# Tensor product of a graph network: the scan's flags and the turn's frames in a PSUM bank, one bank for the sums

### What does this kernel compute?

```python
src, dst = edge_index
R = relu(weight[:, None] @ w1 + b1) @ w2 + b2        # 384 radial weights an edge
Y = spherical_harmonics(edge_attr_3)                 # of the edge's direction, l = 0, 1, 2
Fj = features[src]                                   # 8 scalars and 8 vectors of 3
for i, (mo, lo) in enumerate([(8, 0), (8, 1)]):
    for j, (mi, li) in enumerate([(8, 0), (8, 1)]):
        for k, lf in enumerate(range(abs(lo - li), lo + li + 1)):
            acc += NORM[i] * einsum('euv,ef,evi,ofi->euo', Rb[..., k], Yf, Fb, W3J[lo, lf, li])
out = zeros.at[dst].add(msg)                         # sum over the edges of a node
```

### What does the change do?

A PSUM bank `psF` now holds the flags `same_c` and two pieces of frames, `turn_frame[0]` for the rotation back and `turn_frame[1]` for the rotation. ScalarE copies both from the SBUF tile `frame` at the start of each pack and gives `frame` free. The sums have a single PSUM bank, so each sum waits until the one before it has been copied out, and ScalarE copies the first half's sum within the same pack.

```diff
--- before.py
+++ after.py
@@ -912,8 +912,10 @@
         zrow = sb("zrow4", [1, D])
         ident = k["ident"]
         psR = pb("psR", [P, 2, TRI, 512])
-        psS = pb("psS", [P, SPP, 512])
-        same_c = sb("same_c4", [P, VU, P1])
+        psS = pb("psS", [P, 512])
+        psF = pb("psF", [P, 512])
+        same_c = psF[:, 0:VU * P1].rearrange("p (c t) -> p c t", t=P1)
+        turn_frame = [psF[:, VU * P1 + n * 9 * PACK:VU * P1 + (n + 1) * 9 * PACK].rearrange("p (t c) -> p t c", c=9) for n in range(2)]
 
         w_loaded, zrow_set, rows_set = sem("w_loaded4"), sem("zrow_set4"), sem("rows_set")
         scales_steps, scales_back = sem("scales_steps"), sem("scales_back")
@@ -925,6 +927,7 @@
         ops_copied, turned_ready, turned_copied, ops_free, flags_ready, red_free, scanned, run_copied = (sem(n) for n in (
             "ops_copied", "turned_ready", "turned_copied", "ops_free", "flags_ready4", "red_free", "scanned", "run_copied"))
         seeded, vec_done, pack_begun = sem("seeded"), sem("vec_done4"), sem("pack_begun")
+        frames_ready = sem("frames_ready4")
 
         with nc.Block(no_gpsimd_drain=True) as block:
 
@@ -1003,8 +1006,8 @@
                 def sums(i, s):
 
                     r, q = s % 2, i * (2 * SPP) + s
-                    into = psS[:, s % SPP, 0:GC].rearrange("p (t c) -> p t c", c=COLS)
-                    pe.wait_ge(sum_free, q + 1)
+                    into = psS[:, 0:GC].rearrange("p (t c) -> p t c", c=COLS)
+                    pe.wait_ge(sum_free, q + 2)
                     pe.wait_ge(prod_done, q * (3 * GROUPS) + 3 * GROUPS + 6)
                     order = [j for j in range(FOLDS[s], JC) if not JC // 2 <= j < JC // 2 + FOLDS[s]]
                     for n, j in enumerate(order):
@@ -1016,9 +1019,9 @@
 
 
                 pe.wait_ge(scales_steps, 1)
-                nc.tensor.matmul(psS[0:1, 0, 0:P], tops[:, :], ident[:, :], start=True, stop=True).then_inc(scales_back, 1)
+                nc.tensor.matmul(psS[0:1, 0:P], tops[:, :], ident[:, :], start=True, stop=True).then_inc(scales_back, 1)
                 pe.wait_ge(scales_steps, 2)
-                nc.tensor.matmul(psS[:, 0, 0:3], ones_row[:, :], scales0[:, 1:4], start=True, stop=True).then_inc(scales_back, 1)
+                nc.tensor.matmul(psS[:, 0:3], ones_row[:, :], scales0[:, 1:4], start=True, stop=True).then_inc(scales_back, 1)
                 pe.wait_ge(scales_steps, 3)
                 radial(0, 0)
                 radial(0, 1)
@@ -1040,6 +1043,18 @@
 
                 sources = a["src"].rearrange("(p s) -> p s", s=SLOTS)
 
+                def frames(i, j, begun, more):
+
+                    for n, at, wanted in ((0, j - 1, begun), (1, j + 1, more)):
+                        if wanted:
+                            if n == 1 and at % PACKS == 0:
+                                act.wait_ge(frame_here[at // PACKS % 2], i * 16 + at // TURN * 16 + 16)
+                            slots = at % PACKS * PACK
+                            nc.scalar.activation(turn_frame[n], frame[at // PACKS % 2][:, slots:slots + PACK, :], ACT.Copy).then_inc(frames_ready, 1)
+                    if more and begun and (j - 1) % PACKS == PACKS - 1:
+                        act.wait_ge(frames_ready, i * (2 * TURN) + 2 * j + 1)
+                        act.sem_inc(frame_free, 1)
+
                 def scalars(i, j):
 
                     act.wait_ge(feat_here[j % PACKS], i * (2 * 16 * PACK) + (j // PACKS + 1) * (16 * PACK))
@@ -1059,7 +1074,7 @@
                         act.wait_ge(red_free, i * TURN + j + 1)
                     act.wait_ge(sum_ready, i * (TURN * SPP) + j * SPP + s + 1)
                     nc.scalar.activation(red[j % 2][:, s * NINE:(s + 1) * NINE, :].rearrange("p t c -> p (t c)"),
-                                         psS[:, s, 0:GC], ACT.Copy, scale=scales[:, 2:3]).then_inc(sum_free, 1)
+                                         psS[:, 0:GC], ACT.Copy, scale=scales[:, 2:3]).then_inc(sum_free, 1)
 
                 def seeds(i, j):
 
@@ -1080,18 +1095,21 @@
                                   out[:, :, :].rearrange("p t c -> p (t c)")).then_inc(stored, 16)
 
                 act.wait_ge(rows_set, 1)
+                act.wait_ge(frame_here[0], 16)
                 scalars(0, 0)
                 turned(0, 0)
 
                 def body(i, first, last):
                     for j in range(TURN):
                         begun, more = not (first and j == 0), not (last and j == TURN - 1)
+                        frames(i, j, begun, more)
                         if begun:
-                            for s in range(SPP):
-                                evict(i, j - 1, s)
+                            evict(i, j - 1, SPP - 1)
                             seeds(i, j - 1)
                         if not (first and j < 2):
                             store(i, j - 2)
+                        for s in range(SPP - 1):
+                            evict(i, j, s)
                         if more:
                             scalars(i, j + 1)
                         if j % PACKS == PACKS - 1 and not last:
@@ -1100,8 +1118,9 @@
                         if more:
                             turned(i, j + 1)
                 pairs_apart(act, body)
-                for s in range(SPP):
-                    evict(PAIRS - 1, TURN - 1, s)
+                act.wait_ge(scanned, (CHUNKS * PACKS - 1) * SCANS + 1)
+                frames(PAIRS, 0, True, False)
+                evict(PAIRS - 1, TURN - 1, SPP - 1)
                 seeds(PAIRS - 1, TURN - 1)
                 store(PAIRS - 1, TURN - 2)
                 store(PAIRS - 1, TURN - 1)
@@ -1145,8 +1164,8 @@
                 vec.sem_inc(scales_steps, 1)
                 vec.wait_ge(scales_back, 1)
                 at0 = lambda n: tops0[:, n:n + 1]
-                step(v.tensor_reduce(at0(3), psS[0:1, 0, 0:HID], axis=AX.X, op=ALU.max))
-                step(v.tensor_copy(at0(4), psS[0:1, 0, HID:HID + 1]))
+                step(v.tensor_reduce(at0(3), psS[0:1, 0:HID], axis=AX.X, op=ALU.max))
+                step(v.tensor_copy(at0(4), psS[0:1, HID:HID + 1]))
                 step(v.tensor_tensor(at0(4), at0(4), at0(5), ALU.mult))
                 step(v.tensor_tensor(at0(3), at0(3), at0(4), ALU.max))
                 power_of_two(v, step, at0(3))
@@ -1158,7 +1177,7 @@
                 step(v.tensor_tensor(scales0[:, 3:4], scales0[:, 1:2], at0(5), ALU.mult))
                 vec.sem_inc(scales_steps, 1)
                 vec.wait_ge(scales_back, 2)
-                step(v.tensor_copy(scales[:, 1:4], psS[:, 0, 0:3]))
+                step(v.tensor_copy(scales[:, 1:4], psS[:, 0:3]))
                 step(v.tensor_scalar(new[:, 0, :], new[:, 0, :], scales[:, 1:2], None, ALU.mult))
                 step(v.tensor_copy(whigh[:, :], new[:, 0, :]))
                 step(v.tensor_tensor(wlow[0:HID, :], new[0:HID, 0, :], whigh[0:HID, :], ALU.subtract))
@@ -1173,16 +1192,17 @@
                 step(v.tensor_copy(wlow[HID:P, :], piece))
                 vec.sem_inc(scales_steps, 1)
 
-                def rotate(step, i, j):
+                def rotate(step, i, j, at=None):
 
                     f = feat[j % PACKS]
+                    if at is None:
+                        vec.wait_ge(frames_ready, i * (2 * TURN) + 2 * j - 1)
+                        at = turn_frame[1]
                     vec.wait_ge(feat_here[j % PACKS], i * (2 * 16 * PACK) + (j // PACKS + 1) * (16 * PACK))
-                    if j % PACKS == 0:
-                        vec.wait_ge(frame_here[j // PACKS % 2], i * 16 + j // TURN * 16 + 16)
                     for n in range(3):
                         step(v.tensor_tensor(parts[:, :, n, :].rearrange("p t (i u) -> p t i u", i=3),
                                              f[:, :, VU:D].rearrange("p t (i u) -> p t i u", i=3),
-                                             frame_of(j, n).rearrange("p t (i o) -> p t i o", o=1).to_broadcast([P, PACK, 3, VU]), ALU.mult), hold=False)
+                                             at[:, :, n * 3:(n + 1) * 3].rearrange("p t (i o) -> p t i o", o=1).to_broadcast([P, PACK, 3, VU]), ALU.mult), hold=False)
 
                 def operands(step, i, j):
 
@@ -1194,11 +1214,6 @@
                     step(add_up(0), hold=False)
                     step(add_up(1), hold=False)
                     add_up(2).then_inc(turned_ready, 1)
-
-                def frame_of(j, n):
-
-                    at = j % PACKS * PACK
-                    return frame[j // PACKS % 2][:, at:at + PACK, n * 3:(n + 1) * 3]
 
                 def products(i, j, s, first):
 
@@ -1228,20 +1243,20 @@
                     vec.wait_ge(prod_done, q * (3 * GROUPS) + 3 * GROUPS + 6)
                     v.tensor_tensor(prod[r][:, :, 0:FOLDS[s], :], prod[r][:, :, 0:FOLDS[s], :], prod[r][:, :, JC // 2:JC // 2 + FOLDS[s], :], ALU.add).then_inc(prod_ready, 1)
 
-                def rotate_back(step, i, j):
+                def rotate_back(step, i, j, ending):
 
```

(14 more changed lines are left out.)

### Where does the old version spend its time?

How to read it: one execution, slowest core, us unless ns; L and a number is a source line. 1 busy time by engine, 2 the same in 40 slices (tenths; PEclk the granted TensorE clock), 3 DMA queues, 4 the chain that set the end, 5 groups by cost and what they waited for, 6 DMA issues and landing times. The chain is left out here.

```text
span 8655.7 us, 65301 instructions
## 1 busy us (share of the span) xinstructions
PE 3584.6 (41%) x15884; PEld 2444.0 (28%) x15884; DVE 5469.2 (63%) x8641; ACT 1869.2 (22%) x2288; POOL 6496.9 (75%) x6677
## 2 busy tenths in 40 slices
PE   1000000000000000000058888888888888888882
PEld 0000000000000000000035556555555555555551
DVE  4244433444334443344369989989999999999993
ACT  0133322333223332233101111111111111111110
POOL 7777777777777777777667777777777777777775
PEclk6555555555555555555579999999999999999996
DMA  7344444444444444444222222222222222222221
GB/s 301 91 108 113 113 123 111 108 113 114 124 109 108 113 115 124 108 108 113 63 56 68 67 70 67 66 66 68 67 71 66 68 69 68 66 67 66 70 66 29
DMA packets 417112, 797.23 MB, mean 92 GB/s; under 512 B 166622, under 2 KB 244174, under 8 KB 404798
## 3 DMA queue, kind: packets, MB, share of 16 engines
q1 hardware_dynamic: 152488, 491.52, 19.5%
q0 software_dynamic: 213216, 166.16, 10.7%
q10 hardware_dynamic: 51126, 136.22, 4.1%
HBM read 499.75 MB, written 293.61 MB: 92 GB/s over the span
## 5 line engine op out<-in xcount | busy, mean ns | idle before, releaser
L984 POOL DMA_INDIRECT feat<-scratch_h,src x3132 | 3129.6, 999 | 974.5 <-issue 954.1
L534 POOL DMA_INDIRECT kv<-scratch_kv,src_i x3132 | 2964.8, 947 | 959.4 <-issue 959.4
L1220 DVE TENSOR_TENSOR prod<-psR,ops 128x384 f32<-128x384 f32 (+1 forms) x3132 | 1912.9, 681 | 112.5 <-PE psR L1000 39.8
L1011 PE MATMUL psS<-prod,ident 128*128 128x288 f32 x7656 | 1967.0, 414 | 0.0
L798 PE MATMUL psA<-ident,tail 128*36 128x128 f32 x3 | 0.8, 414 | 3932.5 <-DVEq L823 3932.5
L1011 PEld LDWEIGHTS psS<-prod,ident 128*128 128x128 f32 x7656 | 1491.6, 196 | 412.5 <-issue 11.4
L999 PE MATMUL psR<-whigh,stack 128*128 128x384 f16 x3132 | 1069.0, 342 | 578.5 <-DVE prod L1220 568.5
L798 PEld LDWEIGHTS psA<-ident,tail 128*36 128x36 f32 x3 | 0.3, 128 | 3932.7 <-DVEq L823 3932.6
L688 DVE TENSOR_TENSOR qk<-psQ,kv 128x1728 f32<-128x1728 f32 x58 | 113.5, 1957 | 1558.6 <-DMA kv<-scratch_kv,src_i 1558.6
L1000 PE MATMUL psR<-wlow,capped 128*128 128x384 f16 x3132 | 1067.3, 342 | 0.0
L1047 ACT ACTIVATE ops<-feat 128x144 f32<-128x144 f32 x174 | 56.2, 323 | 2631.5 <-DMA feat<-scratch_h,src 2631.5
(11 more groups left out here) (253 smaller groups left out, 4189.6 us busy)
## 6 DMA issues: line engine op xcount, KB each, us to landing
w_row<-in_wT SPq DMA_DIRECT2D x232, 432.0 KB, 7.9
stack<-scratch_hid SPq DMA_DIRECT2D x174, 576.0 KB
scratch_state<-out ACTq DMA_DIRECT2D x58, 1080.0 KB
kv<-scratch_kv,src_i POOLq DMA_INDIRECT x3132
qin<-scratch_qexp SPq DMA_DIRECT2D x58, 864.0 KB, 8.6
scratch_hid<-high SPq DMA_DIRECT2D x232, 216.0 KB, 3.1
scratch_hid<-low SPq DMA_DIRECT2D x232, 216.0 KB, 3.7
feat<-scratch_h,src POOLq DMA_INDIRECT x3132
```

The costliest lines, as they stand in the source:

```text
L534: nc.gpsimd.indirect_dma_start(kv[b][:, t, :], None, a["kv"], bass.IndirectOffsetOnAxis(ap=src_i[b][:, t:t + 1].bitcast(U32), axis=0)).the ...
L984: nc.gpsimd.indirect_dma_start(feat[h][:, t, :], None, a["h2"], bass.IndirectOffsetOnAxis(ap=src_i[b][:, h * PACK + t:h * PACK + t + 1].bi ...
L1011: nc.tensor.matmul(into, ident[:, :], prod[r][:, :, j, :], start=(n == 0), stop=False)
L1220: v.tensor_tensor(to[:, :, :, lo:lo + n], psR[:, g % 2, :, frm:frm + n * JC].rearrange("p t (j u) -> p t j u", j=JC), ops[j % 2][:, ts, x ...
```

### How long did it take before?

| | |
|---|---|
| median of 3 runs | 8659.73 us (8656.59 to 8665.82) |
| profiled execution, its own time | 8657.77 us |
| profiled execution, span | 8655.7 us |
| busy: PE / DVE / ACT / POOL | 3584.6 / 5469.2 / 1869.2 / 6496.9 us |
| gathers of the tensor product (L984), POOL | 3132, 3129.6 us busy, 999 ns each |
| VectorE multiplications with frames: L1183, L1235 | 286.7 and 287.7 us busy |

### Faster or slower?

Run time stayed within half a per cent, down by 0.3%.

| | before | after |
|---|---|---|
| median of 12 runs each | 8660.03 us | 8635.33 us |
| ratio, 95% interval | | 0.997 [0.9961, 0.9979] |
| gathers of the tensor product, busy | 3129.6 us, 999 ns each | 3104.4 us, 991 ns each |
| last gather starts at | 8481.3 us | 8455.6 us |

What follows compares the result with a forecast made beforehand. The prediction took GpSimd's back-to-back gathers as the bound, with VectorE close behind. A pack would take 22.75 us in place of 23.35, over 174 packs -105 us: 8553 us, range 8505 to 8610.

Steps and rivals of the forecast that it cites:

- GpSimd sets the pace: In the tensor product, GpSimd issues 3132 row gathers back to back, 0.94 us each at best, waiting for no engine.
- the rotations lengthen the gathers and a PSUM operand stops it: Multiplications by frames read SBUF alone and lengthen gathers; a PSUM operand frees about 0.3 us each, 0.6 to 0.7 a pack.
- folds and seed additions would cost only 0.2 to 0.3 us a pack: After the change, folds, seed additions and what is left of the scans may still lengthen some gathers by that much.
- VectorE, at 22.5 us a pack, is what caps the gain: A pack's 23.4 us less VectorE's 0.9 us wait for rows leaves 22.5 us, close behind GpSimd.
- the single sum bank costs nothing: A pack's first sum completes at 6020.8, the second begins at 6022.6; idle ScalarE empties a bank in 0.5 us.

### Why was the prediction wrong?

The prediction forecast 8553 us (-105 us), range 8505 to 8610; measured was 8635 us (-25 us). The direction was right, the size was four times too large.

**Main cause of the measured outcome.** GpSimd's gathers of feature rows (18 indirect DMAs in each of 174 packs of edges) set the pace before and after, and the change shortened them by 25 us in all: 3129.6 to 3104.4 us busy, and the kernel went from 8660.0 to 8635.3 us. A gather that starts while VectorE runs an operation with two SBUF inputs is held until that operation is 0.12 to 0.13 us from its end (0.19 us for a scan). Moving frames and flags to PSUM ended this for the two rotations and the scans: 0.77 us a pack, 133 us in 174 packs. But the two folds and the two seed additions kept two SBUF inputs, and now held gathers for 0.85 instead of 0.23 us a pack, which took 107 us back.

**That GpSimd sets the pace: right.** In either kernel 954 of the 974 us that it is idle ahead of the gathers are its own pause between two of them.

**That the rotations lengthen the gathers and a PSUM operand stops it, 0.6 to 0.7 us a pack: right.** They held them for 0.64 us a pack and now not at all; the scans added 0.12 us. The Trainium skill says in "SBUF — State Buffer", section "Who interferes with whom", that a VectorE instruction with two SBUF inputs contends with a GpSimd instruction that reads SBUF, and one with at most one SBUF input, outside the 2-port perf modes, doesn't. The trace agrees: the products, with one operand in PSUM, and the reductions, with one input, held practically none of the gathers that started beside them, and the multiplications stopped holding them when one operand moved. The same section infers that tensor_tensor leaves descriptor generation alone; here indirect gathers, which read their indices from SBUF, were held by it for up to 0.8 us, and the measurement decides.

**That folds and seed additions would cost only 0.2 to 0.3 us a pack: this step failed.** They cost 0.85 us, 147 us over the 174 packs. The sum took what they cost before, and treated the share of each operation as its own. It is not: a gather starts every 1.25 us, the first fold lasts 1.06 us, and whether it catches a start depends on where the gathers stand. Before, the rotation's hold had set them anew in each pack. One pack of the kernel before, VectorE's and GpSimd's rows:

```profile
7006.81 1.64 DVE L1183 TENSOR_TENSOR parts<-feat,frame 128x432 f32<-128x432 f32 x3 [1.09 <-DMA feat<-scratch_h,src]
...
7016.16 1.06 DVE L1229 TENSOR_TENSOR prod<-prod 128x864 f32<-128x864 f32 x1
```

```profile
7006.92 1.31 POOL L984 DMA_INDIRECT feat<-scratch_h,src  x1 [0.30 <-issue]
...
7016.03 0.94 POOL L984 DMA_INDIRECT feat<-scratch_h,src  x1 [0.31 <-issue]
7017.28 0.95 POOL L984 DMA_INDIRECT feat<-scratch_h,src  x1 [0.30 <-issue]
```

The held gather ends at 7008.23, and from there the starts follow each other every 1.25 us: one at 7016.03, 0.13 us ahead of the fold, the next at 7017.28, just behind it. The fold falls between two starts. With the hold gone the starts stand elsewhere, and the first fold held 0.95 gathers a pack instead of 0.26. The medians over all packs say how: before, the last gather had started 0.27 us ahead of the fold, so the next one started 0.98 us into it, past the point of release at 0.93 us (1.06 - 0.13). In the changed kernel the last had started 0.80 us ahead, so the next one started 0.45 us into the fold and was held for 0.48 us.

Runs with one edit each show that it is this. With the rotation reading SBUF again, all else as changed, the kernel took 8640 us, 5 us more than the changed kernel, although the rotation held gathers for 0.33 us a pack again (worth 58 us if costs added up): the last gather now started 0.42 us ahead of the first fold in the median pack, the fold's share fell from 0.43 to 0.15 us, and the gathers' busy time stayed as it was (3104.2 us against 3104.4). And with the folds turned into copies with one input and of the same length (the addition left out), the changed kernel's gathers lost 83 us of busy time, and those of the kernel before only 12 us.

**That VectorE, at 22.5 us a pack, is what caps the gain: this step failed too; the cap lies at half the forecast gain.** The 22.5 us were the pack less VectorE's wait for rows. But the wait for rows covered another: without it, VectorE waits for TensorE's radial weights, which stand behind the sums (0.93 us a pack with half of the gathers left out, 0.20 us in the kernel before). With half of the gathers left out, GpSimd waiting 12 us a pack, the kernel before took 8592 us, 57 us less than whole on the same chip; with one-input copies in place of every two-input operation (their additions left out) the changed kernel took 8606 us, also 57 us under the kernel before. So even a change that ended every hold would have brought about 57 us, not 105. How much of this floor is TensorE's granted clock, 0.95 and 0.96 in these two kernels against 0.97 in the kernel before, stays open.

**That the single sum bank costs nothing: right for this kernel,** where TensorE waited 0.7 us for ScalarE in the whole run and GpSimd binds. With half the gathers left out the changed kernel took 8608 us and the kernel before 8592 us, 4 runs each with ranges that overlap; whether those 15 us are a cost of the single bank and the copies was not settled.

### What carries over to other kernels?

When an engine that issues back to back is held by chance overlaps with another engine's operations, list every operation that can hold it, not only those that do so in this trace. Removing one hold shifts the phase, and others begin to hit: count the gain as a range from nothing to the full amount until all of them are gone. And a wait that is subtracted to find "what the engine would need alone" may hide another wait behind it; cutting the bounding engine's work in half measured the next bound directly here (8592 us, where the subtraction gave some 8510).

### What did the runs show of the hardware?

A gather (indirect DMA issued by GpSimd) that starts beside a VectorE operation with two SBUF inputs is held until 0.12 to 0.13 us before the end of that one operation, also within a back-to-back group of three, and then takes its usual 0.94 us; the scan with both inputs in SBUF holds as well, until 0.19 us before its end (0.96 gathers a pack before, none after). A `tensor_reduce` over one element copied 128x864 fp32 numbers in 1053 ns, against 1058 ns for the two-input addition of the same size, and held no gather. VectorE's multiplications took 597 ns with the frames in PSUM against 604 ns with both inputs in SBUF.
